# Moving the eight-best differences from VectorE to GpSimd in a product-key memory stage, with another order of work on four engines

### Which function is being tuned?

```
TOPK = 8; h, nk = 8, 32                       # 8 heads, 2 sides of 32 keys each
xn  = batch_norm(x)                           # over all tokens
q   = (xn @ w_q.T)                            # split in 2 sides, 8 heads
sim = einsum('pbnhd,hkpd->pbnhk', q, keys)    # 2 sides x 8 heads x 32 keys per token
s, i = top_k(sim, 8)                          # the eight best keys of each side and head
all_scores = s[0][..., :, None] + s[1][..., None, :]
scores, pk = top_k(all_scores, 8)             # the eight best pairs of 64
o = einsum('bnd,bnhkd->bnhk', inputs, key_in[idx])
o = gelu(o) * softmax(scores)
y = einsum('bnhk,bnhkd->bnd', o, key_out[idx])
```

### Which lines change?

The segment `best_less` is taken from VectorE's list and put on GpSimd's, with the same two waits and the same semaphore; the lists of GpSimd, ScalarE, TensorE and VectorE get a new order and partly new lags. Two waits of TensorE change with the order: `key_scores` waits for `turn_back` of the tile 4 steps earlier in place of 5, and `spread_heads` for `less_best` of the tile 3 ahead in place of 4. All other instructions, their sizes and their number stay.

```
@@ -529,6 +529,15 @@
 
             pool.wait_ge(phase, PHASE["memory"])
 
+            def best_less(T):
+
+                u = T.u
+                best = V8[:, u].rearrange("p (s h) k -> p s h k", s=2)
+                pool.wait_ge(v8_ready, T.now())
+                need(pool, ex_ready, T.before(2))
+                pool.tensor_tensor(best_diff(u), best, best[:, :, :, 0:1].to_broadcast([P, 2, PH, TOPK]), ALU.subtract)\
+                    .then_inc(best_less_ready, 1)
+
             def candidates(T):
                 u = T.u
                 x, y = best_of(u)[:, 0], best_of(u)[:, 1]
@@ -567,7 +576,7 @@
                 pool.wait_ge(top_ready, T.now())
                 pool.tensor_tensor(IN2, IN2, hots[:, :, T.u], ALU.subtract).then_inc(hot_ready, 1)
 
-            staggered(nc, pool, NT, [(0, candidates), (1, second_one_hot), (0, terms)])
+            staggered(nc, pool, NT, [(2, second_one_hot), (0, best_less), (1, terms), (0, candidates)])
 
             pool.wait_ge(phase, PHASE["attn1"])
             staggered(nc, pool, NT, [(0, spread(ATTN["attn1"]))])
@@ -806,7 +815,7 @@
                 need(act, hg_ready, T.before(2))
                 act.wait_ge(h_done, T.now())
                 act.activation(HT[:, T.u], psH, ACT.Gelu).then_inc(h_ready, 1)
-            staggered(nc, act, NT, [(0, normed), (2, key_exps), (5, hidden), (2, best_one_hot), (3, below_least), (3, scaled_one_hots)])
+            staggered(nc, act, NT, [(4, scaled_one_hots), (2, key_exps), (3, best_one_hot), (4, hidden), (0, normed), (3, below_least)])
 
 
             deviations(8)
@@ -1144,7 +1153,7 @@
             def key_scores(T):
                 pe.wait_ge(xb_ready, T.now())
                 need(pe, d_ready, T.before(1))
-                need(pe, back_ready, T.before(5))
+                need(pe, back_ready, T.before(4))
                 pe.matmul(psSim, xb[:, T.u, :], Mk[:, :], start=True, stop=True).then_inc(sim_done, 1)
 
             def hidden(T):
@@ -1155,7 +1164,7 @@
 
             def spread_heads(T):
 
-                pe.wait_ge(d_ready, T.ahead(4, 0, NT))
+                pe.wait_ge(d_ready, T.ahead(3, 0, NT))
                 pe.wait_ge(sides_ready, T.now())
                 need(pe, back_ready, T.before(1))
                 pe.sem_inc(pe_seen, 1)
@@ -1178,7 +1187,7 @@
                 for c in range(CHUNKS):
                     ins = pe.matmul(psM, HG[:, c, :], kout[:, c, :], start=c == 0, stop=c == CHUNKS - 1)
                 ins.then_inc(m_done, 1)
-            staggered(nc, pe, NT, [(6, mixed), (0, key_scores), (4, hidden), (5, turn_weights), (4, spread_heads)])
+            staggered(nc, pe, NT, [(6, mixed), (5, turn_weights), (4, spread_heads), (3, hidden), (0, key_scores)])
 
 
             b1 = ATTN["attn1"]
@@ -1691,15 +1700,6 @@
                 dve.tensor_tensor(keys_diff(u), sim.rearrange("p (s h) k -> p s h k", s=2), top.to_broadcast([P, 2, PH, NKEY]),
                                   ALU.subtract).then_inc(d_ready, 1)
 
-            def best_less(T):
-
-                u = T.u
-                best = V8[:, u].rearrange("p (s h) k -> p s h k", s=2)
-                dve.wait_ge(v8_ready, T.now())
-                need(dve, ex_ready, T.before(2))
-                dve.tensor_tensor(best_diff(u), best, best[:, :, :, 0:1].to_broadcast([P, 2, PH, TOPK]), ALU.subtract)\
-                    .then_inc(best_less_ready, 1)
-
             def top_pairs(T):
 
                 need(dve, share_ready, T.before(2))
@@ -1756,8 +1756,8 @@
                 dve.wait_ge(y_used_m, T.now())
                 dve.sem_inc(x_seen, 1)
                 dve.bn_stats(st_all[:, T.t, :], xs[:, T.t, :])
-            staggered(nc, dve, NT, [(2, top_pairs), (0, top_keys), (2, pair_sums), (7, stats_with_memory), (0, less_best), (3, chosen), (5, gated),
-                                    (3, turn_sides), (4, turn_back), (5, add_memory), (2, pair_shares), (0, best_less)])
+            staggered(nc, dve, NT, [(3, pair_shares), (5, gated), (3, chosen), (4, turn_back), (3, turn_sides), (0, top_keys), (5, add_memory),
+                                    (0, less_best), (7, stats_with_memory), (2, pair_sums), (1, top_pairs)])
```

More of the change, by code:

```diff
@@ L1692, in less_best @@
                                   ALU.subtract).then_inc(d_ready, 1)
[L1694 to L1701, removed]
             def top_pairs(T):
```

### What does the profiler show before the change?

The page is one execution under the profiler, slowest core; times in us unless marked ns, Lnnn a source line. Parts: engine busy times, 40 slices in busy tenths (PEclk is TensorE's granted clock), DMA queues, the critical chain, the costliest instruction groups (busy, mean ns, idle before and its releaser), DMA issues.

```text
span 2653.6 us, 95378 instructions
## 1 busy us (share of the span) xinstructions
PE 2371.3 (89%) x35020; PEld 1870.1 (70%) x35020; DVE 2098.6 (79%) x5467; ACT 1940.6 (73%) x3587; POOL 786.6 (30%) x1029
## 2 busy tenths in 40 slices
PE   2999963876899999999889999899899999999999
PEld 1666642554788888888856676566688788888887
DVE  6777789687799999999767777588766777777776
ACT  1788863546799999999657777688577777777776
POOL 0444420004466666666433333133100000000000
PEclk9999985886899999999989999699799999999999
DMA  5000000000000000000020000011011111111111
GB/s 181 1 0 0 0 16 0 1 0 2 2 0 0 0 0 0 0 0 0 2 65 0 0 0 0 27 44 44 31 45 45 48 56 52 56 52 56 52 56 44
DMA packets 56807, 64.81 MB, mean 24 GB/s; under 512 B 7696, under 2 KB 35088, under 8 KB 56592
## 3 DMA queue, kind: packets, MB, share of 16 engines
q1 hardware_dynamic: 56720, 63.65, 7.9%
HBM read 59.17 MB, written 4.46 MB: 24 GB/s over the span
## 4 chain that ended last, share of the span: by engine, by line
PE 70%; DVE 18%; issue 9%; ACT 1%; DVEq 1%; POOL 1%; DMA 0%; ACTq 0%; POOLq 0%; SPq 0%
PE ps L1027 5%; PE ps L984 5%; PE ps L1012 5%; PE ps L1253 4%; PE ps L1275 4%; PE ps L1277 4%; PE ps L1276 4%; PE ps L1255 4%; PE ps L1254 4%; PE ps L1040 3%; PE ps L999 3%; DVE work L1736 2%; PE ps L1153 2%; DVE work L1737 2%; DVE work L1743 2%
## 5 line engine op out<-in xcount | busy, mean ns | idle before, releaser
L517 POOL TENSOR_TENSOR work<-work,consts_sb 128x1024 f32<-128x1024 f32 x128 | 246.2, 1923 | 443.6 <-ACT work L649 402.0
L1165 PE MATMUL ps<-work 32*32 32x32 f32 x16384 | 249.9, 224 | 45.8 <-DVE work L1691 30.1
L1165 PEld LDWEIGHTS ps<-work 32*32 32x32 f32 x16384 | 242.6, 145 | 60.2 <-issue 60.2
L1894 DVE TENSOR_TENSOR h_low<-consts_sb,h_up 128x1024 fp32r<-128x1024 f32 x128 | 156.8, 1225 | 115.6 <-ACT h_up L871 115.6
L1492 DVE TENSOR_REDUCE work<-ps 128x8 f32<-128x512 f32 x256 | 169.9, 686 | 86.0 <-PE ps L984 80.2
L1253 PE MATMUL ps<-a_low,w_up 128*128 128x512 f32 x512 | 205.7, 402 | 3.5 <-DVE a_low L1851 3.5
L1275 PE MATMUL ps<-h_low,d_up 128*128 128x512 f32 x512 | 199.9, 390 | 2.2 <-DVE h_low L1894 2.2
L1255 PE MATMUL ps<-a_up,w_low 128*128 128x512 f32 x512 | 200.6, 392 | 0.0
L1254 PE MATMUL ps<-a_up,w_up 128*128 128x512 f32 x512 | 200.4, 391 | 0.0
L1277 PE MATMUL ps<-h_up,d_low 128*128 128x512 f32 x512 | 199.5, 390 | 0.0
L1276 PE MATMUL ps<-h_up,d_up 128*128 128x512 f32 x512 | 199.2, 389 | 0.0
(11 more groups left out here) (271 smaller groups left out, 6313.0 us busy)
## 6 DMA issues: line engine op xcount, KB each, us to landing
gates_spread<-gate_rows SPq DMA_DIRECT2D x128, 256.0 KB, 3.1
ctxT_all<-in_ctxT SPq DMA_DIRECT2D x1, 4096.0 KB, 13.0
work<-in_ctx SPq DMA_DIRECT2D x64, 64.0 KB, 1.8
work<-in_ctxT SPq DMA_DIRECT2D x64, 64.0 KB, 1.8
out<-x_all SPq DMA_DIRECT2D x16, 256.0 KB, 3.5
big<-in_up SPq DMA_DIRECT2D x1, 2048.0 KB, 8.5
consts_sb<-in_consts SPq DMA_DIRECT2D x1, 936.0 KB
w<-in_key_inT SPq DMA_DIRECT2D x1, 512.0 KB, 3.7
```

The costliest lines, as they stand in the source:

```text
L517: pool.tensor_tensor(KX[:, u].rearrange("p b (h k) -> p b h k", h=PER_SET), KC[:, u].unsqueeze(2).to_broadcast([P, 2, PER_SET, SEQ]), own_ ...
L1165: ins = pe.matmul(psW[rows, n // 16, :, n % 16], XT[rows, T.u, :, n], YT[rows, T.u, :, n], start=True, stop=True)
L1894: dve.tensor_tensor(h_low[:, n], hid[n], h_up[:, n].bitcast(F32), ALU.subtract).then_inc(h_split, 1)
```

### How fast was the old version?

| | |
|---|---|
| median of 3 runs | 2645.35 us (2643.45 to 2653.53) |
| the profiled execution | 2655.39 us, span 2653.6 us |
| TensorE (PE) busy | 2371.3 us, 89% |
| VectorE (DVE) busy | 2098.6 us, 79% |
| ScalarE (ACT) busy | 1940.6 us, 73% |
| GpSimd (POOL) busy | 786.6 us, 30% |
| mean granted TensorE clock | 0.944 |

### What was expected?

VectorE bounds the kernel at 10.57 us a step; the change leaves the ScalarE-GpSimd ring at 10.39, saving 9.5 us over 53 steps. Less 1.5 at the start, net -8 us from 2645.35 gives 2637, range 2620 to 2665.

### Faster or slower?

The kernel needs nearly the same time, 0.28% less.

| | before | changed |
|---|---|---|
| median | 2651.58 us (2641.27 to 2657.81, 17 runs) | 2643.19 us (2631.84 to 2653.71, 17 runs) |
| ratio to before, 95% interval | | 0.9972 [0.9959, 0.9986] |
| profiled execution | 2655.39 us, span 2653.6 | 2653.71 us, span 2651.9 |
| VectorE / ScalarE / GpSimd busy | 2098.6 / 1940.6 / 786.6 us | 2071.0 / 1955.2 / 808.3 us |

The forecast of 2637 stood against the median of 3 runs, 2645.35; 8 us off the median of these 17 make 2643.6. Twelve later runs of the changed kernel, beside 23 of the kernel before, gave 0.998 [0.9965, 0.9995]. The profiled execution is the slowest of the first 17, so its own total says little; its steps say more.

The account below looks back on a forecast made before the run.

Parts of the forecast that it names:

- VectorE, 9.99 a step: VectorE's work per step in the memory stage falls from 10.57 to 9.99 us once `best_less` leaves it.
- the 96% given as a sign: If the forecast is right, VectorE is busy about 96% of the steady part, idling some 0.4 us a step.
- the slot: The subtraction's 0.58 us a step on VectorE, said to be mostly waiting for GpSimd; alone it took 0.24.
- `best_less` on GpSimd at 0.41, costing nothing: The subtraction takes 0.41 us on GpSimd, which waits 3.26 us a step anyway, so it costs nothing.
- The ScalarE-GpSimd ring, 10.39: `scaled_one_hots`, `terms`, `below_least` in series, once per step in both orders: 10.39 us, the longest term, setting the step.
- the hand-over h: Delay from the end of `terms` on GpSimd to the start of `below_least` on ScalarE, taken as 0.10 us.
- the 9.5 of the sum: Saving in the loop: 53 steps, each falling from 10.57 to 10.39 us, 9.5 us in all.
- The TensorE-VectorE ring, 10.32: New order puts `spread_heads`, `turn_back`, `turn_sides`, `top_keys`, `add_memory` and `turn_weights` in series: 10.32 us a step.
- TensorE's wait for `add_memory`: TensorE idles 0.7 to 1 us before `turn_weights`; rival: the clock falls each step, 2678 us, chance 0.05.
- The start, 1.5 us: Unrolled and first loop steps, TensorE setting the pace: half a 0.46 us bounce over `add_memory` in six steps, 1.5 us.
- The freed slot as a wait in `top_pairs`: Rival: the slot returns as a VectorE wait of the same size, `candidates` now behind `terms`: 2645 us, chance 0.15.
- The end, counted at nothing: Outside the 53 steps the rest was called the same code; the last unrolled steps got no charge.

Follow-up runs that it names:

- two buffers: Changed kernel with a second buffer for the marks, so `terms` waits for `scaled_one_hots` two tiles back, not one: 2643.24 us, ratio 0.9967, step 10.30.
- both rings open: Changed kernel with two mark buffers, one step more between `turn_sides` and `spread_heads`, and `add_memory` ahead of `turn_sides`: 2635.8 us, ratio 0.9944, step 10.11.
- the longer `terms`: Changed kernel with one more GpSimd product of 128x256 in `terms`, into a spare buffer: one execution, 2676.22 us, step 10.96.
- the move alone: Kernel before with `best_less` on GpSimd, GpSimd's other segments one step later, the other engines in their old order: 2647.8 us, ratio 0.998, step 10.435.
- the five of the table: Profiled executions split by stage: two of the kernel before (2655.39, 2647.51 us) and three of the changed kernel (2653.71, 2637.15 us, third total not given).
- the two with other last steps: Changed kernel with `hidden` ahead of `turn_weights` in TensorE's unrolled last steps alone, run twice: ratios 0.9973 and 0.999.

### Why was the prediction right, and where it was not?

- **VectorE, 9.99 a step.** It stopped being the bound, but the term was 0.15 too small: 313.21 / 320 x 10.36 = 10.14 us busy after the change (9.91 with two buffers, 307.98 of 320; 10.07 with both rings open). So VectorE idles 0.22 a step and not 0.4, and is at 98% and not the 96% given as a sign. That the slot was mostly a wait for GpSimd is borne out: the subtraction took 0.24 alone, and beside L568 it ends 0.14 to 0.15 after L568, whenever it starts (slot 0.58 in the old order, 0.46 in the new one). The Trainium skill, GPSIMD Engine Reference, section Specifications, names the interfaces that GpSimd and VectorE share as the place of such contention; the runs agree in the time, with these two numbers, and do not show the place.
- **`best_less` on GpSimd at 0.41, costing nothing.** 0.40, in idle time of which 2.85 us are left: right.
- **The ScalarE-GpSimd ring, 10.39.** It sets the step of the changed kernel, as the longer `terms` and the second buffer show. Its size was 10.36 to 10.37: the hand-over h 0.08 for 0.10, `terms` 5.23 for 5.26. The saving is 0.20 a step, 10.7 us in the loop for the 9.5 of the sum. That it binds took the new order: with the move alone other waits came first, at 10.435.
- **The TensorE-VectorE ring, 10.32.** 10.30, seen once the other was open. Right, and close: only 0.06 lies between the two.
- **TensorE's wait for `add_memory`.** The idle piece before `turn_weights` was to be 0.7 to 1 us; it is 0.85. The clock did not fall in the loop: no stretch of 20 us from 720 to 1260 is below 1.00 in any of the three executions of the changed kernel. In the kernel before it fell twice, where the prediction counted once: at 837.67 and at 742.12, where `mixed` took 3.13. The Trainium skill, TensorE: Matmul & The Clock Gate, section A second HAM failure mode: psum-queue depth-cycling, reports a kernel in which frequent short idles between groups of matmuls made the clock go to and fro; by that rule the loop would have shown less than 1.00, and with 0.85 us idle in every step it does not.
- **The start, 1.5 us.** The means differ by 0.3, or by 1.0 if the other executions with the old and the new list of TensorE are counted in (111.6 over four, 112.6 over eight), and single executions by more than the charge, so it is neither borne out nor refuted.
- **The freed slot as a wait in `top_pairs`, a rival.** In the changed kernel the wait came, but small: L1709 idles 6.8 / 32 = 0.21 us in most steps and starts 0.12 to 0.14 after `candidates` ends, and as VectorE was no longer the bound it cost nothing. With the move alone this rival is what happened: 0.4 us of waits a step.
- **The end, counted at nothing.** This is the step that failed, with "the rest of the 2655 us of the profiled execution is the same code": the sum had no term for the last unrolled steps, where `hidden` now stands right behind `spread_heads`. They cost 4.4 us (61.4 for 57.0); with the old order in TensorE's last steps alone the end is 55.9 and 56.1.

Two misses of opposite sign, 1.2 us too little in the loop and some 3 too little at its two ends (4.4 + 0.3 against 1.5), leave a net of 6.0 in the profiles and 7.4 in the runs, beside the 8 forecast. So the nearness of the total is in part luck.

### What carries over to other kernels?

Where several engines hand tiles round, write down each ring (every hand-over included) next to each engine's own work: relieving the fullest engine gives only the distance to the next of these, here 0.21 of 0.58 us a step (0.13 without the new order), and the way past it is another buffer or lag, as the version with both rings open shows (0.9944). An instruction that waits for another engine's has no fixed price: the same subtraction took 0.24 to 0.82 us, by what it met and when. Look at the unrolled first and last steps by themselves: an order that is good in the loop can be a bad one there. And split a profiled execution by stage before comparing two of them: the loop repeats within about 1 us, while start, end and later stages move by 4 to 7 us each with no edit.

### What did the runs show of the hardware that was not expected?

The same code after the stage took about 1311 us in three of seven executions (the five of the table and the two with other last steps) and 1317 to 1318 in the other four. Part of the difference lies in the first tiles of the second cross attention. The windows view there, 50 us from 330 us after the last statistics, and single stretches of 5 us within it, of the changed kernel's first execution:

```profile
1663.90:1713.90 50.00, 38.80 (x473) 24.47 (x471) 29.12 (x77) 34.53 (x42) 9.22 (x32) 0.69 0.11 30
...
1668.90:1673.90 5.00, 0.45 (x1) 0.18 (x1) 3.69 (x16) 2.53 (x4) 0.00 (x0) 0.50 0.01 1
...
1683.90:1688.90 5.00, 5.00 (x59) 3.40 (x61) 1.94 (x4) 3.17 (x3) 0.59 (x2) 0.50 0.09 26
1688.90:1693.90 5.00, 5.00 (x49) 3.18 (x49) 2.06 (x5) 2.83 (x6) 0.59 (x2) 0.50 0.10 29
...
1698.90:1703.90 5.00, 5.00 (x89) 3.68 (x92) 3.57 (x10) 3.79 (x6) 1.49 (x6) 0.94 0.15 40
```

and of its second:

```profile
1654.10:1704.10 50.00, 38.81 (x558) 25.17 (x555) 32.63 (x86) 38.83 (x47) 10.79 (x36) 0.80 0.12 35
...
1674.10:1679.10 5.00, 5.00 (x61) 3.40 (x61) 1.94 (x4) 3.19 (x3) 0.60 (x2) 0.50 0.10 30
1679.10:1684.10 5.00, 5.00 (x89) 3.43 (x88) 3.58 (x10) 3.91 (x6) 1.41 (x5) 0.99 0.14 39
```

After the same lull, in which TensorE does 0.45 us of work in 5, come 10 us in which it is half busy, all at the lower level of the clock. From then on it is busy all the time; in one execution the clock is back after 5 us of that, in the other after 15 (558 against 473 matmuls in the 50 us). The seven executions fall into the same two groups: 388 to 477 matmuls there, at a clock of 0.59 to 0.73, in the four with the longer time after the stage, and 557 or 558 at 0.80 in the three with the shorter. Both kernels are in both groups. The start of the memory stage, with a granted clock of 0.75 in it before, scatters by 5.7 us in the changed kernel. What decides when the clock returns, no run here shows.
